# Banded attention: the preceding value rows from ScalarE, two rotation buffers, and the value projection ahead of the scores

## What was changed

ScalarE writes both halves of `Vs` from PSUM: the tile's first 64 rows into this tile's buffer, its last 64 into the next tile's. VectorE's copy `v_before` and its semaphore are gone, and `Vs` has four buffers. The rotation products `rope` have two buffers instead of one. TensorE's program has the value projection ahead of the scores, and ScalarE's has `v_copy` ahead of `exp`, to match.

```diff
-        VR = 3
+        VR, VSR = 3, 4
-        rope = sb("rope", [P, 2, 2, SPAN])
+        rope = sb("rope", [P, 2, 2, 2, SPAN])
-        Vs = sb("Vs", [P, VR, GW])
+        Vs = sb("Vs", [P, VSR, GW])
...
             def mix(n):
                 pe.wait_ge(pt_out, n + 1)
                 pe.wait_ge(v_out, n + 1)
-                pe.wait_ge(vprev, n + 1)
                 after(pe, on_out, n - 1)
...
             for n in range(N + 1):
                 if n:
                     turn_prob(n - 1)
+                if n + 1 < N:
+                    project_v(n + 1)
                 if n < N:
                     scores(n)
-                if n + 1 < N:
-                    project_v(n + 1)
                 if n:
                     mix(n - 1)
...
             def v_copy(n):
                 act.wait_ge(p_v, n + 1)
                 after(act, p_m, n - VR)
-                after(act, vprev, n - VR + 1)
-                nc.scalar.copy(Vs[WIN:P, n % VR, :], ps_v[0:WIN, :])
+                nc.scalar.copy(Vs[WIN:P, n % VSR, :], ps_v[0:WIN, :])
+                nc.scalar.copy(Vs[0:WIN, (n + 1) % VSR, :], ps_v[WIN:P, :])
                 nc.scalar.copy(V[:, n % VR, :], ps_v[:]).then_inc(v_out, 1)
...
                 if n:
                     prob_copy(n - 1)
+                if n + 1 < N:
+                    v_copy(n + 1)
                 if n < N:
                     exp(n)
-                if n + 1 < N:
-                    v_copy(n + 1)
...
                 if c == 0:
-                    after(dve, rot, U - 1)
-                nc.vector.tensor_tensor(rope[:, c, 0, :], ps_u[:, c, :], cos[:, at], ALU.mult)
-                nc.vector.tensor_tensor(rope[:, c, 1, :], ps_u[:, c, :], sin[:, at], ALU.mult).then_inc(u_read, 1)
+                    after(dve, rot, U - 2)
+                nc.vector.tensor_tensor(rope[:, U % 2, c, 0, :], ps_u[:, c, :], cos[:, at], ALU.mult)
+                nc.vector.tensor_tensor(rope[:, U % 2, c, 1, :], ps_u[:, c, :], sin[:, at], ALU.mult)\
+                    .then_inc(u_read, 1)
...
-            def v_before(n):
-                after(dve, v_out, n - 1)
-                after(dve, p_m, n - VR)
-                nc.vector.tensor_copy(Vs[0:WIN, n % VR, :], V[P - WIN:P, (n - 1) % VR, :]).then_inc(vprev, 1)
...
                 if n < N:
                     mask_max(n)
-                if n + 1 < N:
-                    v_before(n + 1)
                 if n:
                     o_norm(n - 1)
```

More of the change, by code:

```diff
@@ L1092, in window_stage @@
             sem(n) for n in ("p_u", "u_read", "rot", "p_v", "p_s", "p_pt", "p_m", "p_ot", "p_y"))
-        masked, maxed, exp_out, inv_out, pt_out, v_out, vprev, on_out, o_hi, o_lo, y_add = (
-            sem(n) for n in ("masked", "maxed", "exp_out", "inv_out", "pt_out", "v_out", "vprev", "on_out", "o_hi",
+        masked, maxed, exp_out, inv_out, pt_out, v_out, on_out, o_hi, o_lo, y_add = (
+            sem(n) for n in ("masked", "maxed", "exp_out", "inv_out", "pt_out", "v_out", "on_out", "o_hi",
                              "o_lo", "y_add"))
@@ L1167, in mix @@
                 pe.wait_ge(v_out, n + 1)
-                pe.wait_ge(vprev, n + 1)
                 after(pe, on_out, n - 1)
                 for h in range(GH):
-                    for e, v in enumerate((Vs, V)):
+                    for e, v in enumerate((Vs[:, n % VSR, :], V[:, n % VR, :])):
                         q = slice(e * WIN, (e + 1) * WIN)
                         last = nc.tensor.matmul(ps_m[q, h * DH:(h + 1) * DH], pT[:, h, q],
-                                                v[:, n % VR, h * DH:(h + 1) * DH], start=True, stop=True)
+                                                v[:, h * DH:(h + 1) * DH], start=True, stop=True)
                 last.then_inc(p_m, 1)
@@ L1272, in _ @@
             high_wo(0)
-            act.wait_ge(zeroed, 3)
+            act.wait_ge(zeroed, 2)
             v_copy(0)
@@ L1357, in _ @@
                                             wv_hi[:, 0, :, :].bitcast(F32), ALU.subtract).then_inc(v_low, 1)
-            dve.wait_ge(zeroed, 3)
-            v_before(0)
             for n in range(N + 1):
@@ L1392, in combine @@
                         nc.gpsimd.tensor_copy(K[:, 1, pair, :, 0:WIN], K[:, 0, pair, :, SPAN:KC])
-                nc.gpsimd.tensor_tensor(real, rope[:, 0, 0, :], rope[:, 1, 1, :], ALU.subtract)
-                nc.gpsimd.tensor_tensor(imag, rope[:, 1, 0, :], rope[:, 0, 1, :], ALU.add).then_inc(rot, 1)
+                nc.gpsimd.tensor_tensor(real, rope[:, U % 2, 0, 0, :], rope[:, U % 2, 1, 1, :], ALU.subtract)
+                nc.gpsimd.tensor_tensor(imag, rope[:, U % 2, 1, 0, :], rope[:, U % 2, 0, 1, :], ALU.add).then_inc(rot, 1)
             def low(u, g):
@@ L1412, in _ @@
             nc.gpsimd.memset(K[:, 0, :, :, 0:WIN], 0.0).then_inc(zeroed, 1)
-            nc.gpsimd.memset(V[:], 0.0).then_inc(zeroed, 1)
-            nc.gpsimd.memset(Vs[:], 0.0).then_inc(zeroed, 1)
-            pool.wait_ge(zeroed, 3)
+            nc.gpsimd.memset(Vs[0:WIN, 0, :], 0.0).then_inc(zeroed, 1)
+            pool.wait_ge(zeroed, 2)
             for U in range(AHEAD):
```

## What the kernel has to compute

```python
qkv = jnp.einsum('bnd,ed->bne', x, w_qkv)
q, k, v = (to_heads(t) for t in jnp.split(qkv, 3, axis=-1))  # 16 heads of 128
q, k = _rope(q, k, offset=0)
valid = (j > i - 64) & (j <= i)                              # band of 64 keys
scores = jnp.where(valid, jnp.einsum('bhnd,bhkd->bhnk', q, k) / sqrt(128), -inf)
out = jnp.einsum('bhnk,bhkd->bhnd', softmax(scores), v)
y = jnp.einsum('bni,di->bnd', out.reshape(B, N, 16 * 128), w_o)
```

## Baseline

| | |
|---|---|
| time, median of 3 runs | 2022.97 us (2021.12 to 2024.22) |
| profiled execution | 2023.04 us, span 2021.2 us |
| PE busy in the span | 1764.0 us (87%) |
| DVE, ACT, POOL busy | 1376.3, 767.0, 770.3 us |
| 1020 to 1600 us (this attention): PE, DVE, ACT, POOL busy | 562.28, 389.96, 258.24, 189.44 of 580.00 us |
| granted clock of TensorE in that stretch | 0.99 of full speed |

### Profiler output for the unedited kernel

One profiled execution on the slowest core, in us unless ns is written; L12 is line 12 of the kernel. 1 busy time (PEld: TensorE's weight loads), 2 busy tenths in 40 slices (PEclk: granted clock), 3 DMA queues, 4 the chain that ended last, 5 costly groups with the idle time before them and its releaser, 6 DMA issues. The chain is left out here.

```text
span 2021.2 us, 39574 instructions
## 1 busy us (share of the span) xinstructions
PE 1764.0 (87%) x14355; PEld 1464.3 (72%) x14355; DVE 1376.3 (68%) x2721; ACT 767.0 (38%) x1887; POOL 770.3 (38%) x1005
## 2 busy tenths in 40 slices
PE   5999999999999999992699999999999857749990
PEld 3888888888888888871367777777777635638880
DVE  5777777777777787776766766766766457615545
ACT  3444444444444444431234444444444341213330
POOL 3333433334333433334442422423423014637771
PEclk9999999999999999995599999999999878969995
DMA  2100010000970000000110100100000051277755
GB/s 93 48 0 0 0 48 0 0 0 17 374 6 0 1 1 0 0 0 8 69 42 2 36 8 2 43 1 2 2 1 2 1 204 55 97 193 200 209 166 224
DMA packets 72797, 108.88 MB, mean 54 GB/s; under 512 B 24988, under 2 KB 53852, under 8 KB 72028
## 3 DMA queue, kind: packets, MB, share of 16 engines
q1 hardware_dynamic: 62300, 77.51, 13.8%
q0 software_dynamic: 9216, 25.44, 3.5%
q10 hardware_dynamic: 1152, 4.19, 0.5%
HBM read 62.30 MB, written 45.09 MB: 53 GB/s over the span
## 5 line engine op out<-in xcount | busy, mean ns | idle before, releaser
L795 POOL TENSOR_TENSOR a_ms<-a_ms,a_esq 128x4 f32<-128x4 f32 x64 | 14.2, 222 | 447.2 <-DVE a_ms L710 447.2
L1876 POOL DMA_INDIRECT ys<-m_yb,m_dest x128 | 122.7, 958 | 73.7 <-ACT m_yb L1975 43.6
L1250 ACT ACTIVATE b_prob<-b_sc,b_nmax 128x128 f32<-128x128 f32 x256 | 99.7, 391 | 124.6 <-DVE b_nmax L1316 124.6
L1305 DVE TENSOR_TENSOR b_rope<-b_ps_u,rope_cos 128x512 f32<-128x512 f32 x128 | 88.5, 691 | 56.6 <-PE b_ps_u L1130 47.5
L1130 PE MATMUL b_ps_u<-xh,b_w_hi 128*128 128x512 f32 x256 | 114.1, 446 | 9.1 <-DVE b_rope L1306 7.2
L596 DVE RECIPROCAL a_rz<-a_ps_sz 128x256 f32<-128x256 f32 x64 | 112.5, 1757 | 3.5 <-PE a_ps_sz L344 3.5
L1393 POOL TENSOR_TENSOR b_Q<-b_rope 128x512 f32<-128x512 f32 x32 | 41.5, 1296 | 186.8 <-DVE b_rope L1306 186.8
L684 DVE TENSOR_TENSOR a_mix_m<-a_ps_av,square_consts 128x512 f32<-128x512 f32 x64 | 44.3, 692 | 98.0 <-PE a_ps_av L430 98.0
L1242 ACT COPY b_pT<-b_ps_t 128x512 f32<-128x512 f32 x64 | 37.5, 586 | 188.7 <-PE b_ps_t L1162 188.7
L555 ACT ACTIVATE a_sq<-a_ps_og 128x512 f32<-128x512 f32 x64 | 38.2, 597 | 176.9 <-PE a_ps_og L450 161.5
L1130 PE MATMUL b_ps_u<-xh,b_w_lo 128*128 128x512 f32 x256 | 102.3, 400 | 0.0
(11 more groups left out here) (336 smaller groups left out, 6057.9 us busy)
## 6 DMA issues: line engine op xcount, KB each, us to landing
xs<-a_zeros SPq DMA_DIRECT2D x32, 528.0 KB, 14.9
m_xb<-xs SPq DMA_DIRECT2D x32, 528.0 KB
wgu_all<-wgu SPq DMA_DIRECT2D x4, 2048.0 KB, 15.1
b_w_raw<-Wb SPq DMA_DIRECT2D x12, 512.0 KB, 5.0
m_wd<-wd SPq DMA_DIRECT2D x2, 2048.0 KB, 18.1
f_got<-ys SPq DMA_DIRECT2D x8, 512.0 KB, 14.5
f_got<-ys ACTq DMA_DIRECT2D x8, 512.0 KB, 14.9
X<-x SPq DMA_DIRECT2D x2, 1024.0 KB, 7.2
```

The source lines that it names most:

```text
L1250: last = nc.scalar.activation(prob[:, n % 2, h, :], sc[:, h % 2, h // 2, :], ACT.Exp, bias=nmax[:, at:at + 1], accum_out=den[:, n % 2, 0, ...
L1305: nc.vector.tensor_tensor(rope[:, c, 0, :], ps_u[:, c, :], cos[:, at], ALU.mult)
L1876: pool.indirect_dma_start(ys, bass.IndirectOffsetOnAxis(ap=dest[:, i % HOMES, j:j + 1], axis=0), yb[:, i % RING, j // 2, j % 2, :], None). ...
```

## Measured

The kernel now needs 1.3% more time.

The changed kernel takes 2048.36 us (2044.81 to 2050.64, 6 runs) against 2021.68 us for the kernel before in the same comparison (6 runs): ratio 1.0132, 95% interval 1.0117 to 1.0147, which is 26.7 us more. The profiled execution took 2044.92 us, with a span of 2043.1 us.

A forecast was written before the change was run, and what follows sets the result against it. TensorE was taken to set the attention stage's pace (busy 562.28 of 580.00 us). Added to the kernel before, 59 x 0.72 = 42 us plus 4 us for the last steps gave 2068 us, range 2048 to 2082.

The forecast's parts named there:

- The output projection is released by the low part of the outputs: Attention step: VectorE's low part starts at 1233.42, the projection's load follows at 1234.18, so delaying that instruction delays every step.
- The reciprocal reaches the exponentials' end and passes the delay on: VectorE's in-order queue: the reciprocal, ahead of the rotation, waits for the last exponential and moves from 1231.23 to about 1232.8.
- ScalarE has room for the third copy: ScalarE before the exponentials: the added value copy binds nothing, since ScalarE waited 1.93 us there.
- Without its copy VectorE gains nothing in the steps: VectorE: its copy of the preceding rows lay beside the exponentials, so removing it was said to free nothing that binds.
- 0.72 us more in each of 59 steps: Steps with a rotation behind them: delay left after the rotation's slack, 0.7 to 0.75 us each, 42 us in all.
- The 1.59 us of value projection delay the scores by as much: TensorE: projecting values first puts 1.59 us ahead of the scores, so the last exponential ends about 1.59 us later.
- The last steps cost 4 us more: Last steps, short of TensorE work between scores and exponentials: estimated at 4 us more together.
- The second rotation buffer removes no wait: Rotation on VectorE: a second buffer saves nothing, as the rotation waited for TensorE and the trace shows no buffer wait.
- The rival of the forecast: VectorE's rotation: 0.82 us of slack swallows nearly all the delay, kernel ends at 2020 us; chance of within 0.2%: 0.05.

## Afterwards

### Why the prediction was right in its direction, and where its size was off

The main cause of the longer time is the new order on TensorE. The value projection ahead of the scores makes the exponentials end later, the reciprocal of the denominators waits for them at the head of VectorE's work, and behind it wait the rotation, the low part of the outputs and TensorE's output projection. With the old order alone put back the kernel took 2023.55 us, 1.0008 times the kernel before; with the new order alone it took 2052.80 us; and in the changed kernel, with only the reciprocal moved behind the first half of the rotation, 2014.91 us against 2048.36. The same move in the old order left the time as it was (2022.88 us, 1.0004 times the kernel before).

The forecast was 2068 us (2048 to 2082), some 46 us more than before, and the measurement 2048.36, which is 26.7 us more. That is 0.4 us inside the lower end of the range: the mechanism was right, the size was 1.7 times too large. Point by point:

- **The output projection is released by the low part of the outputs: held.** Its weight load follows that instruction's start by 0.76 us before and 0.75 us after, and moves with it.
- **The reciprocal reaches the exponentials' end and passes the delay on: held.** VectorE waits 1.12 us in front of it in every step (57.3 us in 51 steps), and nothing behind it waits any more. The Trainium skill, in "PSUM — Partial Sum Buffer", section "Engine vs sequencer instructions", says that the queues of ScalarE, VectorE and GpSimd are strict first-in, first-out. This trace agrees for VectorE: in the changed kernel the rotation started at 1237.86, 0.10 us behind the reciprocal. By the 1.72 us from the unit's first load to the rotation before, I would estimate 1237.24 for it with nothing in its way.
- **ScalarE has room for the third copy: held.** The copies end 0.74 us before the exponentials are released; with the order put back and the copy kept the ratio was 1.0008, at most 1.0019.
- **Without its copy VectorE gains nothing in the steps: held.** With the new order alone, VectorE's copy kept, 57 intervals between VectorE's additions to `X`, one a step, took 558.8 us; in the changed kernel, without the copy, 559.0.
- **0.72 us more in each of 59 steps: too large.** A step went from 9.39 to 9.80 us, 0.41 us more. This is the term that was mis-sized, and it divides along the chain from one output projection to the next. To the scores: 2.07 us before (1224.79 to 1226.86), 3.46 after (1230.00 to 1233.46), so 1.39 more and not 1.59. Exponentials to reciprocal: 1.68 us where 1.73 was forecast. Reciprocal to rotation: 0.10 us where 0.17, its whole duration, was counted. Together 0.32 us less, and 0.41 + 0.32 is 0.73, the forecast's term of 0.7 to 0.75 us.
- **The 1.59 us of value projection delay the scores by as much: this step failed.** The projection takes 1.60 us up to the scores after (1231.86 to 1233.46), as expected. What was overlooked is the joint in front of it. From the load of the turned probabilities the value projection's load comes 0.43 us later (1231.43 to 1231.86), where the scores' load took 0.64 us, as these weight loads of the kernel before show. So 0.43 + 1.60 stand in place of 0.64, which is the 1.39 us:

```profile
1224.79 0.19 PEld L1190 LDWEIGHTS b_ps_y<-b_wo_hi,b_oT_hi 128*128 128x128 f32 x1 [0.59 <-issue]
...
1226.22 0.46 PEld L1162 LDWEIGHTS b_ps_t<-square_consts,b_prob 128*128 128x128 f32 x4
1226.86 0.86 PEld L1154 LDWEIGHTS b_ps_s<-b_K,b_Q 64*64 64x64 f32 x32 [0.17 <-issue]
```

- **The last steps cost 4 us more: too large.** The last six intervals between additions to `X` sum to 55.71 us before and 56.55 after, 0.8 us more. The 57 intervals ahead of them took 534.6 us before and 559.0 after, 24.4 us more, and 0.4 of this is a single interval near the start. Together with the filling (from the first unit's load to the first output projection), 0.8 us shorter, the stage makes 24.4 us between the two traces. The profiled executions also differ by 2.7 us, the other way, before the stage begins, in code that is the same, so the 26.7 us of the medians is the number to compare with; what makes the 2.3 us beyond the stage stays open.
- **The second rotation buffer removes no wait: wrong for the filling of the stage, right for the steps.** In the filling, before the steps begin, VectorE did wait for GpSimd with one buffer, as its timeline before shows:

```profile
1006.51 0.69 DVE L1305 TENSOR_TENSOR b_rope<-b_ps_u,rope_cos 128x512 f32<-128x512 f32 x1 [1.23 <-POOL b_Q L1394]
...
1012.62 0.69 DVE L1305 TENSOR_TENSOR b_rope<-b_ps_u,rope_cos 128x512 f32<-128x512 f32 x1 [2.49 <-POOL b_K L1394]
...
1017.80 0.69 DVE L1305 TENSOR_TENSOR b_rope<-b_ps_u,rope_cos 128x512 f32<-128x512 f32 x1 [2.70 <-POOL b_Q L1394]
```

With two buffers the first value projection starts 20.1 us behind the first unit instead of 24.9. (The change also shortens GpSimd's zeroing of the value buffers at the start of the stage. That held nothing back: before, GpSimd waited 3.41 us for VectorE behind it.) In the changed kernel nearly all of it is lost at once: the first scores stand behind a second value projection, which waits for ScalarE to empty the accumulators. These are the weight loads after:

```profile
1018.06 0.19 PEld L1140 LDWEIGHTS b_ps_v<-b_wv_hi,xh 128*128 128x128 f32 x1 [2.40 <-issue]
...
1020.16 1.59 PEld L1154 LDWEIGHTS b_ps_s<-b_K,b_Q 64*64 64x64 f32 x32 [0.65 <-issue]
```

The first output projection comes 39.5 us behind the first unit (994.18 to 1033.66), before 40.3 (996.88 to 1037.15).

The rival of the forecast, that the 0.82 us in which the rotation waited for TensorE swallow the delay, was right in kind and short in size: the distance from reciprocal to rotation shrank by 0.89 us (0.99 to 0.10), and the delay was 1.39 us. With 0.07 us less from the scores to the reciprocal (4.30 instead of 4.37) and 0.02 less from the rotation to the output projection, this leaves the 0.41 us of a step.

### What to carry to other kernels

When work is moved ahead of a long chain on the engine that sets the pace, follow the delay through each engine's own order: an instruction that waits for the late result holds up everything behind it on its engine, needed or not. Here the moved projection and a reciprocal that nothing needs until the next step's normalization cost 26.7 us together, and moving the reciprocal turned that into a gain of 0.33% over the kernel before. Subtract the slack where the chain already waited, and price the moved block by the distance between the loads on both sides of its new place, since the joints change with it.

### What the runs showed that was not expected

- The new order has the shorter step once nothing is held up: 9.25 us against 9.39 before and 9.42 with the old order put back, 0.14 us less than before, though TensorE does the same products. The joint behind the turned probabilities saves 0.2 us, as above. From the first half of the rotation to the output projection 0.06 us are lost, 2.02 instead of 1.96, with the reciprocal now in between; the other distances of the step agree within 0.03 us.
- With the same delay of the scores, the place of one instruction of 0.17 us decides over 33.5 us.
- The last six intervals, which have no unit to project, differ far more between executions than the steps do: 55.7 us before, 56.6 in the changed kernel, 59.2 with the new order alone, 57.9 and 52.7 with the reciprocal moved in the new and in the old order, and 64.3 with the old order put back. TensorE came from stretches full of work at 1.00 (the upper level, 2.4 GHz; the lower is 1.2 GHz). The granted clock then was 0.83 to 0.92 in the windows before, where TensorE was busy for 10.68 of the first 15.00 us, and 0.67 to 0.77 with the old order put back, where it was busy for 9.60. In the shortest of the six it was 0.89 to 1.00. Each is one execution of its kernel, so how much of the 9.6 us between the fastest and the slowest run with the old order put back (2020.12 to 2029.73) comes from there is not shown.
